# A graph network's scatter by sources, with a wait for the landing at every sixth scatter

**Profile.** One profiled execution on the slowest core, in us unless ns is written; L12 is line 12 of the kernel. 1 busy time (PEld: TensorE's weight loads), 2 busy tenths in 40 slices (PEclk: granted clock), 3 DMA queues, 4 the chain that ended last, 5 costly groups with the idle time before them and its releaser, 6 DMA issues. The chain is left out here.

```text
span 11075.1 us, 136222 instructions
## 1 busy us (share of the span) xinstructions
PE 5290.2 (48%) x31850; PEld 4445.9 (40%) x31850; DVE 4883.3 (44%) x15713; ACT 2413.2 (22%) x7482; POOL 6178.5 (56%) x6393
## 2 busy tenths in 40 slices
PE   5333365666761004355556788883333333333333
PEld 3111154666750002144444788882333332332333
DVE  7333376444530002555556677774333333333333
ACT  0000011333320001255554677770000000000000
POOL 3666602555557772166662566655666566656665
PEclk8565577888975556667667999995555555555555
DMA  1000001111110000111113899981111111111111
GB/s 32 2 2 2 2 30 46 43 41 37 41 23 13 16 15 25 41 44 44 44 44 101 322 324 323 325 309 47 46 46 46 51 46 46 45 51 45 46 46 51
DMA packets 374158, 803.40 MB, mean 73 GB/s; under 512 B 136011, under 2 KB 179341, under 8 KB 373374
## 3 DMA queue, kind: packets, MB, share of 16 engines
q0 software_dynamic: 296832, 702.37, 21.5%
q1 hardware_dynamic: 68286, 81.82, 2.2%
q10 hardware_dynamic: 8640, 14.44, 0.4%
HBM read 731.32 MB, written 66.88 MB: 72 GB/s over the span
## 5 line engine op out<-in xcount | busy, mean ns | idle before, releaser
L2090 POOL DMA_INDIRECT edge_rows<-tab,all_slots x2352 | 2219.4, 944 | 1356.9 <-issue 664.7
L2147 PE MATMUL edge_psum<-edge_rows,edge_onehot 128*128 x4992 | 1211.9, 419 | 2245.4 <-DVE edge_onehot L2117 1459.6
L2147 PEld LDWEIGHTS edge_psum<-edge_rows,edge_onehot 128*128 128x128 f32 x4992 | 1045.8, 310 | 2411.6 <-issue 2411.6
L2127 DVE TENSOR_TENSOR acc_acc<-acc_acc,edge_psum 128x128 f32 x2496 | 716.3, 287 | 2301.3 <-remote 1143.1
L185 POOL DMA_INDIRECT edge_rows<-tab,edge_slots x832 | 814.8, 979 | 838.2 <-DMA edge_slots<-slots_s 376.6
L1895 PE MATMUL edge_p_m<-edge_rows,edge_onehot 128*128 128x128 f32 x9984 | 1177.1, 278 | 194.5 <-DVE edge_rows L1862 98.3
L1895 PEld LDWEIGHTS edge_p_m<-edge_rows,edge_onehot 128*128 128x128 f32 x9984 | 1138.0, 193 | 233.6 <-issue 193.0
L185 POOL DMA_INDIRECT edge_rows<-tab,acc_pair_src x832 | 839.8, 1009 | 700.4 <-DMA acc_acc<-in_edge_type 286.1
L926 POOL DMA_INDIRECT all_x<-tab_src,all_slots x784 | 743.5, 948 | 865.0 <-issue 476.6
L536 POOL DMA_INDIRECT slots_d<-all_slots,pro_row_d x782 | 752.2, 962 | 598.4 <-DVE pro_row_d L650 362.4
L1827 ACT ACTIVATE edge_rows<-edge_rows,edge_coef 128x128 f32<-128x128 f32 x3328 | 995.1, 387 | 368.8 <-DMA edge_rows<-tab,acc_pair_src 338.2
(11 more groups left out here) (420 smaller groups left out, 9445.0 us busy)
## 6 DMA issues: line engine op xcount, KB each, us to landing
edge_rows<-tab,all_slots POOLq DMA_INDIRECT x2352
tab<-tab_o SPq DMA_DIRECT2D x50, 512.0 KB, 2.6
edge_rows<-tab,edge_slots POOLq DMA_INDIRECT x832
edge_rows<-tab,acc_pair_src POOLq DMA_INDIRECT x832
tab_src<-all_x SPq DMA_DIRECT2D x50, 260.0 KB, 2.1
all_x<-tab_src,all_slots POOLq DMA_INDIRECT x784
slots_d<-all_slots,pro_row_d POOLq DMA_INDIRECT x782
slots_s<-acc_pays,acc_row_s POOLq DMA_INDIRECT x782
```

The source lines that it names most:

```text
L2090: pool.indirect_dma_start(out=rows[:, (g % R3) * G + j, :], out_offset=None, in_=D[f"tab3_{layer}"][:, :], in_offset=bass.IndirectOffsetOn ...
L2127: v.tensor_tensor(at, at, psum[:, slot % 2, j * P:(j + 1) * P], ALU.add).then_inc(q["added"], 1)
L2147: m = pe.matmul(psum[:, slot % 2, j * P:(j + 1) * P], onehot[:, slot % 2, j, :], flat(rows[:, ds(values[j], 1), :]), start=True, stop=True)
```

**Old kernel.**

| what | us |
|---|---|
| median of 3 runs | 11066.37 (11062.09 to 11094.31) |
| the profiled execution, its own time | 11077.11 |
| its span in the profile | 11075.1 |
| GpSimd busy | 6178.5 (56%) |
| TensorE busy | 5290.2 (48%) |
| VectorE busy | 4883.3 (44%) |
| scatters by source (L192), 782 in all, busy | 787.6, mean 1007 ns |

**Computes.**

```python
edge_index = jnp.stack([src, dst])
h = jnp.maximum(_layernorm(x), 0.0)
x = x + L0(h, edge_index, edge_type_4, ...)   # edge MLP by type, then a GRU
h = jnp.maximum(_layernorm(x), 0.0)
x = x + L1(h, edge_index, ...)                # attention, below
...
# L1: rows = edge_index[0] (src), cols = edge_index[1] (dst)
x = jnp.tanh(features)
neighs = x[cols]
score = neighs @ high_atts[l] - ALPHA * (neighs @ diff_atts[l])
m = segment_max(score, rows); e = jnp.exp(score - m[rows])
att = e / segment_sum(e, rows)[rows]
out = segment_sum(neighs * att[:, None], rows)
x = jnp.tanh(out)
```

**Change tried.** After every sixth scatter by source (columns 5, 11, 17, ...) GpSimd waits until the semaphore of that scatter has counted all scatters of its parity up to and including it. The scatters of even and odd columns count on two semaphores, 16 for each scatter; every sixth column is odd.

```diff
+BURST = 6
 ...
 def scatter_by_source(pool, K, D, first, last):
 
     for c in range(first, last):
+        done = K["scattered"][2 + c % 2]
         pool.indirect_dma_start(out=D["slots_s"][:, :], out_offset=bass.IndirectOffsetOnAxis(ap=K["row_s"][:, c:c + 1], axis=0),
-                                in_=K["pays"][:, c, :], in_offset=None).then_inc(K["scattered"][2 + c % 2], 16)
+                                in_=K["pays"][:, c, :], in_offset=None).then_inc(done, 16)
+        if c % BURST == BURST - 1:
+            pool.wait_ge(done, 16 * (c // 2 + 1))
```

**Predicted.** With the waits, GpSimd's scatters would end the middle stage near 4510 us (VectorE near 4140 us) instead of 4636 us; this gain of about 125 us, carried through all that follows, gave 10940 us, range 10860 to 11060 us.

**After the run.** Faster: a run takes 2.4% less time than it did.

The kernel got faster: 11072.26 us before, 10807.77 us after, both measured together; the ratio is 0.9761 with a 95% interval of 0.9741 to 0.9780, some 264 us. The range forecast began at 10860 us.

What follows compares the result with a forecast made beforehand.

Steps and rivals of the forecast that it cites:

- VectorE's slowed steps, not the stream, set the end of the stage: Middle stage before the change: VectorE idles about 20 us per step; slots read 372 us after the last scatter's record ended.
- the stream took over as forecast: Middle stage after the change: GpSimd's scatters end the stage, slots read near 4510 us instead of 4636 us.
- the steps were slow because of a backlog: Middle stage: VectorE's slow steps outlast the scatters by some 25 us, like a backlog, so pauses should shrink them.
- the steps would shrink to half at most: Middle stage: even at half of 20 us for each of some 48 steps, VectorE would end near 4140 us.
- the stream's price: Middle stage: 124 added waits at 2.0 us each, 250 us, so GpSimd's scatters end near 4510 us.
- The landing had been put at 2.3 us: Middle stage: a scatter's landing takes 2.3 us, of which 0.3 us is the pause following every record anyway.
- The other side: Middle stage: 3.3 us landings win nothing; 5 us ones end it 210 us later, about 11280 us; slower by over 0.3%: 0.16.

**Why the kernel got faster, and why the forecast fell short.**

The main cause: with scatters coming every 1.26 us (1.37 us on average over the stage, with all that delayed them), the completion of TensorE's work reached VectorE for one step every 22.40 us only; the wait slows the scatters to 1.45 us (1.50 us on average), and at that pace the delays all but vanish. VectorE's waiting before its 52 reductions fell from 680.3 to 14.3 us, its chain ended 463 us after the stage's first load instead of 1375 us, and the stage then ended with the stream, 1131 us after that load instead of 1393 us. The forecast was a gain of some 125 us; the kernel gained 264 us.

Point by point:

- That VectorE's slowed steps, not the stream, set the end of the stage: right. Before the change the next table was stored 18 us before the stage ended; after it, 668 us before, and the stream took over as forecast.
- That the steps were slow because of a backlog, since they outlast the stream by 25 us: right as far as it went. With the wait at every twelfth scatter the idle time before a step grew from 2.4 to 22 us over some eight bursts. But the forecast counted on the pauses as such. At most four scatters out without a pause (1.26 us each) gained nothing, and so did waits at every twelfth (1.36 us each); short pauses of 0.92 us after every sixth (1.37 us each) gained 0.24%. An even pace of 1.51 us, with no wait for a scatter, gained 1.9%. By the same reasoning a wait at every twelfth would have promised a gain too, so that the wait at every sixth was slow enough was partly luck.
- That the steps would shrink to half at most, so that VectorE ended near 4140 us: too cautious, it ended near 3703 us, but harmless, since the stream ended the stage either way.
- The step that failed is the stream's price, put at 124 waits x 2.0 us = 250 us. The stream from the first scatter's start to the last's grew by 100.6 us only. It failed in two parts: a wait was priced too high, and the time that the stream itself lost before the change was left out. The profile after gives the first part, GpSimd's waits in the stage (us in all, times, longest):

```profile
POOL slots_s L194 <- DMA slots_s<-acc_pays,acc_row_s: 198.3, 122, 6.9
```

Less the 0.30 us that precede any scatter, that is 198.3 - 122 x 0.30 = 162 us, 1.33 us a wait: 1.1 us where it is quiet and more (idle times of 2.2 to 3.6 us) while the coefficient steps move 172 GB/s. The landing had been put at 2.3 us behind the end of the scatter's record, above the 1.63 us that the nearest row, a gather's first use, gave; for that raise there was no row, and 1.63 - 0.30 = 1.33 us happens to be the measured mean. Seen from the record's start a quiet landing is 0.96 + 1.40 = 2.36 us: the forecast gave to the time behind the record what the whole transfer takes. (The Trainium skill, DMA: Bandwidth & Descriptors, section "Anatomy of one DMA — SWDGE (gpsimd) path", gives about 2.0 us as the fixed cost of one transfer that GpSimd issues; the 2.36 us here, from the record's start to the wait's end, lie somewhat above it.)

- The second part was not in the sum at all. Before, 745 scatters at 1.2625 us (the pace of an undisturbed stretch) would have taken 940.6 us and took 1019.2 us: 79 us were lost to scatters that took longer or started later beside the late steps (after one of them a scatter took 1.92 us instead of 0.96 and the next started 0.88 us after it instead of 0.30). Now it is 1119.8 - 940.6 - 161.7 = 17.5 us. So 162 us of waits came, 61 us of such delays went, and the 250 us of the forecast were 101 us. With that the sum gives 4264 + 101 = 4365 us for the end of the stream; its last record ended at 4361 us, as the stage began 3.5 us earlier, and the slots were read at 4371 us.
- The other side, that a landing could take 5 us under this stream: single waits did (up to 6.9 us), but half of them were 1.41 us or less, and after 24 scatters in a row the mean was 1.45 us.

What stays open is what fills up. It isn't a pile of scatters that have not landed (with at most four out, none was ever waited for), nor the clock of TensorE (granted 0.50 of full speed in slow and fast steps alike), nor full DMA engines (7% busy in the slow steps). And the trace can't tell whether TensorE's matmuls or its signals were held back.

**What to carry to other kernels.**

When several engines slow down together while GpSimd issues indirect transfers without a break, compare the recorded end of TensorE's work with the start of what waits for it: a lag of many us in that direction alone makes the stream a suspect, and a run with a slower stream tells; here it shortened the stage. Look at how delays develop from step to step: a growing one suggests a rate that is exceeded, and here the pace, not the kind of wait, was what to set. When pricing a wait for a transfer, take the idle time that it adds behind the record, not the whole transfer.

**What the runs showed of the hardware.**

- Scatters of 128 pieces of 8 bytes from GpSimd delayed TensorE's completions when they came every 1.26 to 1.37 us where undisturbed, and hardly when they came every 1.45 to 1.63 us (means over the stage: 1.37 to 1.40 us, and 1.50 to 1.70 us). Nothing was tried in between, nor with gathers or larger pieces.
- The delay grows until one step is released every 22.40 us and stops there: so it was before (3624.44 to 3646.84 us), with at most four scatters out (3706.79 to 3729.19 us) and with the wait at every 24th (3717.95 to 3740.35 us). After the stream's end it took about 25 us until steps were short again. The time seems to go by the number of TensorE's instructions: steps of 8 matmuls and 8 weight loads were 22.40 us apart, field steps with some 5 us of matmul records as well as coefficient steps with 0.50 us, and the 7 transposes with 7 weight loads between them kept ScalarE until 19.64 us after the field steps' last completion (3537.16 to 3556.80 us; 19.60 or 19.61 us with at most four scatters out and with the wait at every twelfth and every 24th). That is 1.40 us for each instruction; what serves them at that rate was not found.
- In quiet stretches the landing of a scatter was seen 1.40 us after its record (the median wait was 1.41 us), whether 3, 6, 12 or 24 scatters went before; the longest wait was 6.9 us.
